# Two attention masks by half-array products, and a projection placed ahead of the turn of probabilities

### What does this kernel compute?

```python
q = q * cos * scale + rotate_half(q) * sin * scale      # after l2norm
k = k * cos * inv + rotate_half(k) * sin * inv
...
mask = (it < jb) | (it > jb + w) | (jb == -1)
sim = jnp.einsum('bhwie,bhwje->bhwij', bq, bk2) * QK_SCALE
sim = jnp.where(mask, -jnp.finfo(sim.dtype).max, sim)
attn = jax.nn.softmax(sim, -1)
out = jnp.einsum('bhwij,bhwje->bhwie', attn, bv2)
```

### Which lines change?

The identity `ident16` gives way to `pick`, whose lower and upper 64 rows each pick mask rows: rows 0 to 31 of a half go to query rows 0 to 31, and rows 32 to 63 of it to the other three windows, whose masks are alike. The mask of the even heads' bank is then a product over array rows 0 to 63, that of the odd heads' bank one over rows 64 to 127. The first tile's mask is cut in both halves. Setup has the selects that build `pick` on GpSimd and one copy fewer on VectorE. In TensorE's step, the third projection (`project(Tn, i_n, 2)`) goes ahead of the two turns of probabilities. The order on the other engines stays.

```diff
--- before.py
+++ after.py
@@ -1579,7 +1579,7 @@
         b_1 = sb("b_1", [P, 6])
         vec = sb("vectors", [P, 3])
         table = sb("rotary", [P, TILES, 2, 4 * ROPE])
-        ident16 = sb("ident16", [P, P], BF16)
+        pick = sb("window_row_pick", [P, P], BF16)
         mask = sb("mask", [P, 8, LD], BF16)
         mask_first = sb("mask_first", [P, 8, LD], BF16)
         norm_bias = sb("norm_bias", [P, 1])
@@ -1730,9 +1730,19 @@
                     after(pool.affine_select(out=rows, in_=rows, pattern=[[0, 8], [-1, LD]], compare_op=ALU.is_ge, fill=MASKED,
                                              base=WINDOW, channel_multiplier=1))
                 after(pool.tensor_copy(mask_first[:, :, :], mask[:, :, :]))
-                rows = mask_first[0:WINDOW, :, :]
-                after(pool.affine_select(out=rows, in_=rows, pattern=[[0, 8], [1, LD]], compare_op=ALU.is_ge, fill=MASKED,
-                                         base=-WINDOW, channel_multiplier=0))
+                for lo in (0, LD):
+                    rows = mask_first[lo:lo + WINDOW, :, :]
+                    after(pool.affine_select(out=rows, in_=rows, pattern=[[0, 8], [1, LD]], compare_op=ALU.is_ge, fill=MASKED,
+                                             base=-WINDOW, channel_multiplier=0))
+
+                after(pool.memset(pick[:, :], 0.0))
+                for lo in (0, LD):
+                    first = pick[lo:lo + WINDOW, 0:WINDOW]
+                    after(pool.affine_select(out=first, in_=first, pattern=[[1, WINDOW]], compare_op=ALU.not_equal, fill=1.0,
+                                             base=0, channel_multiplier=-1))
+                    others = pick[lo + WINDOW:lo + LD, WINDOW:P].rearrange("p (w c) -> p w c", w=3)
+                    after(pool.affine_select(out=others, in_=others, pattern=[[0, 3], [1, WINDOW]], compare_op=ALU.not_equal, fill=1.0,
+                                             base=0, channel_multiplier=-1))
 
             @block.vector
             def _(dve):
@@ -1741,7 +1751,6 @@
                 dve.memset(norm_bias[:, :], float(0.5 * np.log(NORM_SCALE)))
                 for i in range(2):
                     dve.memset(v[i][:, :, :], 0.0)
-                dve.tensor_copy(ident16[:, :], ident)
                 for b in range(BATCH):
                     x = X[:, b * SEQ:b * SEQ + SEQ]
                     up, down = halves(XA, b * PITCH, SEQ)
@@ -1929,7 +1938,8 @@
                 at_least(pe, x1_ready, t - 1)
                 m = mask_first if i == 0 else mask
                 for r in range(2):
-                    pe.matmul(s_b[r][:, :], lhsT=ident16[:, :], rhs=m[:, :, :].rearrange("p h c -> p (h c)"), start=True, stop=False,
+                    rows = slice(r * LD, r * LD + LD)
+                    pe.matmul(s_b[r][:, :], lhsT=pick[rows, :], rhs=m[rows, :, :].rearrange("p h c -> p (h c)"), start=True, stop=False,
                               skip_group_check=True)
                 for e in range(PAIRS):
                     for w in range(4):
@@ -2050,11 +2060,11 @@
                 elif piece == 3:
                     ff_linear(F, g, 0)
                     ff_linear(F, g, 2)
+                if has_a:
+                    project(Tn, i_n, 2)
                 if has_c:
                     turn_probs(t - 1, 0, job + 4)
                     turn_probs(t - 1, 1, job + 5)
-                if has_a:
-                    project(Tn, i_n, 2)
                 score(T, i)
                 if has_a:
                     project(Tn, i_n, 3)
```

### What does the profiler show before the change?

How to read it: one execution, slowest core, us unless ns; L and a number is a source line. 1 busy time by engine, 2 the same in 40 slices (tenths; PEclk the granted TensorE clock), 3 DMA queues, 4 the chain that set the end, 5 groups by cost and what they waited for, 6 DMA issues and landing times. The chain is left out here.

```text
span 6415.0 us, 168706 instructions
## 1 busy us (share of the span) xinstructions
PE 5582.1 (87%) x68448; PEld 2964.3 (46%) x68448; DVE 4269.9 (67%) x6118; ACT 3930.9 (61%) x7279; POOL 3112.6 (49%) x2540
## 2 busy tenths in 40 slices
PE   6888899979996777659999999999899999999997
PEld 2333333333332222225555555555555555555654
DVE  3989311156674998977776677776677767677775
ACT  4433344426664565547777777777777777777776
POOL 2555100030002444456666666666666666666664
PEclk8999899979998788789999999999999999999998
DMA  0000000011000000022223222222222232222222
GB/s 23 1 0 0 27 0 0 0 43 21 15 8 4 0 1 0 0 95 61 61 62 84 58 58 74 71 59 57 79 60 62 61 84 57 59 74 68 59 62 61
DMA packets 180525, 267.98 MB, mean 42 GB/s; under 512 B 40960, under 2 KB 67279, under 8 KB 178895
## 3 DMA queue, kind: packets, MB, share of 16 engines
q1 hardware_dynamic: 179790, 257.63, 15.3%
HBM read 42.99 MB, written 12.78 MB: 9 GB/s over the span
## 5 line engine op out<-in xcount | busy, mean ns | idle before, releaser
L1861 POOL TENSOR_TENSOR d_units<-d_rotated,d_inverse_norms 128x512 f32<-128x512 f32 x768 | 966.9, 1283 | 1089.3 <-ACT d_inverse_norms L2138 1089.3
L2289 DVE TENSOR_TENSOR d_rotated<-d_p_bank,d_rotary 128x1024 f32<-128x1024 f32 x768 | 940.7, 1225 | 810.7 <-ACT d_squares L2120 697.8
L1909 PE MATMUL d_p_bank<-d_w_qkv,d_x 128*128 128x512 f32 x2304 | 1208.4, 613 | 71.0 <-DMA d_w_qkv<-in_d_wqkv 39.2
L2120 ACT ACTIVATE d_squares<-d_p_bank 128x512 f32<-128x512 f32 x768 | 825.1, 1074 | 365.2 <-PE d_p_bank L1909 364.5
L1854 POOL TENSOR_TENSOR d_rotated<-d_rotated 128x512 f32<-128x512 f32 x768 | 966.7, 1273 | 152.4 <-DVE d_rotated L2289 152.0
L557 POOL TENSOR_TENSOR c_state_times_c<-c_state,c_c_rows 128x512 f32<-128x512 f32 x256 | 347.1, 1377 | 407.6 <-DVE c_state L658 328.8
L1921 PE MATMUL d_t_bank<-ident,d_units 128*128 128x128 f32 x3072 | 422.6, 277 | 119.7 <-ACT d_q_turned L2147 89.2
L1921 PEld LDWEIGHTS d_t_bank<-ident,d_units 128*128 128x128 f32 x3072 | 341.7, 141 | 391.3 <-issue 259.8
L1383 ACT ACTIVATE q_probs<-q_t_bank 128x512 f32<-128x512 f32 (+3 forms) x768 | 341.6, 491 | 242.8 <-PE q_t_bank L1276 173.4
L1458 DVE TENSOR_REDUCE q_piece_max<-q_s_bank 128x1 f32<-128x512 f32 (+3 forms) x608 | 375.5, 658 | 171.3 <-PE q_s_bank L1249 82.4
L2292 DVE TENSOR_REDUCE d_square_sums<-d_squares 128x8 f32<-128x512 f32 x768 | 487.5, 676 | 0.0
(11 more groups left out here) (344 smaller groups left out, 10331.1 us busy)
## 6 DMA issues: line engine op xcount, KB each, us to landing
d_v_windows<-d_v SPq DMA_DIRECT2D x1152, 128.0 KB, 2.4
d_v_windows<-d_v SPq DMA_DIRECT2D x768, 64.0 KB, 2.0
d_w_qkv<-in_d_wqkv SPq DMA_DIRECT2D x36, 256.0 KB, 4.7
q_q_all<-q_parts_dram SPq DMA_DIRECT2D x128, 64.0 KB
rotary_of_layers<-d_rotated SPq DMA_DIRECT2D x5, 1024.0 KB, 3.9
d_rotary<-rotary_of_layers SPq DMA_DIRECT2D x10, 512.0 KB, 4.5
q_parts_dram<-q_q_parts SPq DMA_DIRECT2D x8, 384.0 KB, 10.0
d_w_o<-in_d_wo SPq DMA_DIRECT2D x6, 512.0 KB, 6.3
```

Source lines behind the costliest of these rows:

```text
L1861: pool.tensor_tensor(unit_qk[:, n, :, :].rearrange("p h d -> p d h"), rot[:, n, 0, :].rearrange("p (d h) -> p d h", h=8), inv_n[:, 8 * n:8 ...
L1909: pe.matmul(p_b[n % 2][:, :], lhsT=xs[i % 2][:, :], rhs=w_qkv[:, n * LANES:n * LANES + LANES], start=True, stop=True).then_inc(proj, 1)
L2120: act.activation(sq[:, n % 2, :].rearrange("p (h d) -> p d h", h=8), p_b[n % 2][:, :].rearrange("p (d h) -> p d h", h=8), ACT.Square).then ...
L2289: dve.tensor_tensor(out, x, turn, ALU.mult).then_inc(rope_ready, 1)
```

### How fast was the old version?

| what | value |
|---|---|
| median of 3 runs | 6421.09 us (6418.64 to 6422.05) |
| profiled execution, its own time | 6416.75 us |
| its span in the profile | 6415.0 us |
| mean granted clock of TensorE | 0.944 |
| busy: PE, PEld, DVE, ACT, POOL | 87%, 46%, 67%, 61%, 49% |
| mask products (L1932), 128x512 bf16 | 384, each 379 ns |
| first and last mask product start | 2841.4 and 6336.7 us |
| from 5000 to 5200 us: PE busy, granted clock | 187.4 us, 1.00 |

### Did it help?

New time over old: 0.9985, so close to no change.

| | before | after |
|---|---|---|
| median | 6417.49 us (22 runs) | 6407.87 us (22 runs) |
| ratio, 95% interval | | 0.9985 (0.9978 to 0.9992) |
| profiled execution, its span | 6415.0 us | 6404.1 us |
| start of the first to start of the last mask product | 3495.2 us | 3483.7 us |
| stops of PE of over 0.15 us inside the score and attention products | 70, 42.1 us | 70, 73.4 us |

What follows compares the result with a forecast made beforehand. The prediction took TensorE to set the pace, its few gaps mostly waits for ScalarE's copies. Gap and mask gains less late-square costs gave -0.67 us per four steps, -32 us over 48 groups; it forecast 6387 us, range 6350 to 6420.

Steps and rivals of the forecast that it cites:

- Its few gaps are mostly waits for ScalarE's copies: TensorE in the local layers: busy for over 90% of the stretches shown, its few gaps mostly waits for ScalarE's copies.
- The projection fills the gap before the turn of probabilities: TensorE's wait before that turn, 44.9 us in 160 steps: the moved third projection can fill it.
- The late squares of the moved projection: ScalarE squares projection 2 later, behind its copies of turned probabilities; projection 4 then starts about 0.36 us later.
- the two kinds of step without that gap: Two of four tile-step kinds, told apart by feed-forward piece, without a gap before the turn: 0.36 us lost in each.
- The kinds with the gap: The other two step kinds: one gains its 0.75 us gap plus 0.21 for masks, the next 0.43 without masks.
- The masks, 0.21 us a step: The pair of mask products ahead of the scores: as half-array products they overlap, giving back 0.21 us a step.
- The sum of undisturbed steps, -32 us: Gains and costs of the four step kinds: -0.67 us per group of four steps, -32 us over 48 groups.
- The strongest way to the other side: Half-array mask products do not overlap: two kinds cost 0.57 us each, the others gain 0.75 and 0.3; +4 us.

### Why was the prediction wrong?

The forecast was 6387 us, 34 us faster, and the measured change was 9.6 us. The main cause is a cost that the sum did not have at all: TensorE's stops for its own instructions. They come in blocks of 256, and the score products of a step, like those of the attention, are 256 instructions that are used up in about 1.5 to 2.2 us. Where an instruction block ends late in one of them, TensorE stops until the next block is there: it does so at 70 of the 384 places where one ends in scores or attention. The change made these stops longer, from 42.1 to 73.4 us in all with 70 stops in either kernel, which is 31 us. With the ends of the instruction blocks (the borders) moved to a good place, where only 8 or 9 stops are left, by taking out 21 redundant waits in a round of 8 steps and adding waits in setup, the old kernel took 6368.3 us and the changed one 6323.1 us: the change is worth 45 us when its gain is not taken back. 45 less 31 is 14, near the 9.6 us measured; the 45 are good to some 10 us. With the ends of the blocks moved to a bad place instead, by 63 instructions in setup, the same two kernels took 6439.3 and 6420.5 us.

Step by step:

- "Its few gaps are mostly waits for ScalarE's copies": incomplete, and this is the step that failed. Among TensorE's waits before the change stood 27.1 us inside the scores, for which the profile shows no cause ("issue"), and the forecast put their change at nothing without a reason. They depend on what runs ahead of the scores. The third projection, 0.86 us for 4 instructions, stood between the begin of a block's fetch and the scores; with it moved ahead, the time from the begin of the fetch to the end of the old block fell from 1.93 to 1.22 us (medians over the stops inside the scores), and it was still 2.5 us from the begin of the fetch until TensorE ran on. With the projection moved alone the stops were 73.8 us, with the masks alone 53.6 us.
- The projection fills the gap before the turn of probabilities: right. That wait for ScalarE's copies, 44.9 us in 160 steps, vanished.
- The late squares of the moved projection, 0.36 us net in each of the two kinds of step without that gap: right in kind, wrong in size and place. From attention to attention, in 16 steps of two rounds in which nothing stops in scores or attention, these two kinds grew by 0.64 and 0.21 us. The wait for the rotary product appeared, 16.5 us in 160 steps, and 21.7 us with the block ends in the good place, where it stands in a third kind too, 0.18 us behind the attention. The kinds with the gap became shorter by 0.93 and 0.78 us, where 0.96 and 0.43 us were forecast. So this price was paid and more than covered; it is not what took the gain back.
- The masks, 0.21 us a step: mis-sized. The half products do overlap, 0.39 us for the pair instead of 0.59, but a weight load of 0.10 us is no longer hidden, which leaves 0.11 us a step with the masks alone (143.2 us in a round of 8 steps against 144.1). On top of the moved projection they gave nothing in a round without stops (142.4 and 142.3 us with and without them).
- The sum of undisturbed steps, -32 us (the forecast itself says -34): the rounds without a stop gave 1.75 us each, 42 us over 24 rounds, and 45 us were measured with the ends of the blocks in the good place. That the total came near is in part luck, as its terms were not right: the masks were to carry it, and gave nothing beside the moved projection, which did all of it.
- The strongest way to the other side was said to be masks that do not overlap, with the change then worth +4 us. They do overlap. And the +4 us were summed wrong: by the forecast's own working the 0.36 us are set by when the bank of the next projection comes free, whatever the masks do, so they would have stayed 0.36 and not become 0.57. With the projection moved alone the kernel was 19.4 us faster. The way that counted was not named.

What stays open: with the projection moved alone the kernel was 19.4 us faster than before on its chip (ratio 0.9969, 0.9957 to 0.9981), with both parts 9.6 us (0.9985, 0.9978 to 0.9992). The intervals overlap, and whether the masks harm or do nothing beside the moved projection is not settled. Nor was it tried what decides when a block's fetch begins, and so why the change let it begin closer to the end of the old block; that the projection no longer stands between the two is read from the timelines.

### What carries over to other kernels?

Where a kernel with long unrolled code has blocks of many small products, read the waits put down to issue that stand inside such a block, and count instructions. If the stops lie multiples of 256 apart, as all 70 did here, suspect the fetch of instructions, and expect that a reordering can lengthen them without touching their number: with a long product taken away from right ahead of the scores they went from 42 to 73 us. Here the place of the borders, the ends of the blocks of 256, was worth more than the change: 21 fewer waits a round and 186 instructions in setup took the changed kernel from 6408 to 6323 us, and 63 instructions fewer in setup cost it 97 us. So compare two versions of such a kernel in their rounds without stops, or with the borders fixed, or a gain of 0.7% can look like 0.15%, as it did here.

### What did the runs show of the hardware?

- TensorE's instructions arrive in packets of 16.4 KB (529 packets, 8.67 MB). Before the stops inside the scores the packet took 0.9 to 1.8 us, before and after the change, and the first product came 1.37 us after it had landed (medians of 1.36 to 1.39 us in the six kernels that have over 40 such stops). "Runtime: NRT & Kernel Launch" of the Trainium skill, section "Instruction fetch mechanics", counts the cost as mostly hidden; here it is so at 314 of 384 block ends in scores and attention, and the other 70 cost 42 us before and 73 us after the change. With the borders in a bad place 130 stops cost 112 us.
- Where the end of an instruction block falls decides whether it costs time. A score block is 256 instructions, used up in 1.5 us. Before the change no stop came where the end fell in its first 128 instructions (97 blocks), and 47 of 71 blocks stopped where it fell behind the first 160.
- Two bf16 products of 64 rows by 512 columns on the two row halves ran together in 0.39 us, against 0.387 us for one. "TensorE: Matmul & The Clock Gate" of the Trainium skill, section "Part 3: Packing small matmuls — row/col tiling", has such products run concurrently, and the trace agrees. The weight load ahead of the pair, 0.10 us, was hidden under the projection with the full array and was not with the half array (from the projection's start to the mask's 0.86 and 0.96 us).
